# A fused GNN, attention and MoE kernel: order of the projection, the rank sums and the expert search within a turn

## The chip, the cores and the metric
One core of a Trainium2 chip. The metric is the time of one execution on the device in microseconds (us), the median of several runs. The core has five engines with queues of their own: PE (TensorE, matmuls and turns by matmul), DVE (VectorE), ACT (ScalarE), POOL (GpSimd, which also issues the indirect DMAs) and SP (SyncE, which issues the plain DMAs). They wait for one another through semaphores only.

## The reference
128 batches of 128 tokens with 128 features; adj is 128x128 per batch. `_layernorm` has no weights.

```python
def gnn(x, adj, eps, W1, b1, rms_weight, W2, b2):      # hidden width 512
    agg = eps * x + einsum('bnm,bmd->bnd', adj, x)
    h = silu(rmsnorm(agg @ W1 + b1, rms_weight))
    return h @ W2 + b2

def ffn(x, ...):                       # attention, then a mixture of experts
    h = rmsnorm(x, ln1_w)
    q, k, v = h @ wq.T, h @ wk.T, h @ wv.T     # 4 heads, 2 of keys and values, width 32
    q, k = rope(q), rope(k)
    att = softmax(causal(q @ k.T / sqrt(32)))
    x = x + (att @ v) @ wo.T
    flat = rmsnorm(x, ln2_w)
    probs = softmax(flat @ router_w.T)         # 8 experts
    tp, ti = top_k(probs, 2); tp = tp / (tp.sum() + 1e-9)
    for e in range(8):
        hh = silu(flat @ w1[e].T) * (flat @ w3[e].T)
        out = out + weights[:, e:e + 1] * (hh @ w2[e].T)
    return x + out

x = x + gnn(layernorm(x), adj, ...)
x = x + ffn(layernorm(x), ...)
```

## The kernel before, in words
Two stages. The **attention stage** does the GNN, the attention, the router and the sorting of the rows by expert, for groups of 4 batches (32 groups, 512 token columns each). The **expert stage** then takes 270 tiles of 128 rows, sorted by expert, through the experts and adds them to the output. The change touches the attention stage only.

The attention stage is a pipeline written out by hand. `pipelined` (L246) takes for each engine a list of pairs (stage, step): in turn i a step with stage A works on group i, B on i − 1, C on i − 2, D on i − 3, Z on i + 1 and Y on i + 2. A small letter only hands a step that group's number, for its waits. The lists are each engine's order of work; turns 4 to 29 run in a hardware loop, the others are written out, and the three turns after the last group have lists of their own. So one turn of PE holds parts of three groups:

- stage A, the GNN of group i: `aggregate` (bank pa2, copied to `agg` by ACT's `agg_out`), `gram_aggregate` (pa0) with DVE's `gram_product`, `mean_square` (four columns, read by DVE's `ms_out`), `spread` (the scale of each row laid out over a bank, pb2, copied to `rrms_cols` by ACT's `rrms_out`), `hidden_1` and `hidden_2` (four chunks of 128x512, alternately in pa0 and pa1, scaled by DVE's `scale_hid` and taken through SiLU by ACT's `silus`), `gnn_out` (added to x by DVE's `x1_half`).
- stage B, the attention up to the scores: `hn_turn`, `keys`, `queries`, `values` (pb0, copied to `v` by ACT's `v_out`; the router's share is in the same matmul), `masks` and `scores` (pb1 to pb4). DVE rotates keys and queries (`ropes_k`, `ropes_q`, `q_sum`) and takes the maxima of the scores (`maxes_1`, `maxes_2`).
- stage C: `probs_turn_1` and `probs_turn_2` turn the probabilities by matmul, DVE and ACT copy them out, `attend` makes the attended values (pb0 before), `rsum_turn` the inverse sums, DVE's `yT_out` multiplies both, `project` applies wo (pa1 and pa2), DVE's `x2_out` adds the residual and makes the router's logits. `choose` on DVE finds the eight logits in order (MAX), their distance to the greatest, their places (MAX_INDEX, which is a MATCH_VALUE_LOAD and a FIND_INDEX8 in the profile), and marks the two chosen experts. `ranks` on PE counts with 14 small matmuls how many rows stand ahead of each in its list (pb0), and `ranked` on DVE makes the row's place of it.
- stage D: `gates` and `slots` on DVE, and on POOL `sums_out` (x plus x2, L413) and eight indirect DMAs that scatter the rows to their lists.

The bank pb0 is shared by values, attended values and rank sums, which is why `values` waits for `yT_done`, `attend` for `ranked_done` and `ranks` for `v_done`. `hidden_1` waits with its second chunk for `logits_done`, since DVE reads the projection out of pa1:

```python
                for n in range(2):
                    if n and c is not None:
                        pe.wait_ge(S("logits_done"), c + 1)
                    pe.matmul(pa[n][:], w1g[:, cols(n)], agg[:], start=True, stop=True).then_inc(S("hid_psum"), 1)
```

## Time and profile before
| what | value |
|---|---|
| median of 3 runs | 1393.7 us (1393.68 to 1393.77) |
| the profiled execution | 1398.17 us |
| its span, first to last instruction | 1396.3 us |
| mean granted PE clock over the span | 0.98 |
| busy over the whole span: PE, ACT, POOL, DVE | 94%, 79%, 74%, 68% |
| attention stage, expert stage | up to about 800 us, from about 800 us |

A row of a timeline reads: start in us, how long it took in all, the engine, the line in the kernel before, the operation, what it writes <- what it reads, and how many instructions stand in the row (xN); in brackets how long the engine was idle before it and what ended that. Tiles of one name and different number (pa0, pa1) show as one. Consecutive instructions of an engine overlap by some 0.1 us in the records, so a step's share of the engine's time is best taken from one start to the next.

### The profile page before, as it was taken

How to read it: one execution, taken by the hardware profiler on the slowest of the kernel's cores; microseconds unless marked ns; L12 is line 12 of the kernel's file. 1: busy time of each engine (PE TensorE's matmuls, PEld its weight loads, DVE VectorE, ACT ScalarE, POOL GpSimd, SP SyncE). 2: the span in 40 equal slices, each digit the busy share in tenths (PEclk: the TensorE clock that was granted, in tenths of full speed). 3: DMA queues.
4: the chain of work that ended last, by engine and by line, in shares of the span. 5: the costliest groups of instructions: out<-in, count | busy, mean ns of one | idle time of the engine just before them, and what ended most of it. 6: DMA issues, size and time to landing. Idle time of an engine off the chain costs nothing.

```text
span 1396.3 us, 43923 instructions
## 1 busy us (share of the span) xinstructions
PE 1314.2 (94%) x11268; PEld 1094.1 (78%) x11301; DVE 943.1 (68%) x3210; ACT 1096.3 (79%) x2987; POOL 1030.5 (74%) x1178
## 2 busy tenths in 40 slices
PE   6999999999999999999998299999999999999996
PEld 4676666666666676766665199999999999999996
DVE  4789899999898999998988344444444444444443
ACT  2798989898988898989898277777777777777774
POOL 3378888888877888888886657777777677777775
PEclk9999999999999999999999599999999999999998
DMA  2721111111111112111111244444444544444443
GB/s 103 243 61 62 53 61 53 63 51 63 51 63 44 66 49 65 55 61 53 61 40 38 70 60 62 64 61 61 64 62 63 75 61 62 63 62 61 61 64 37
DMA packets 124181, 89.88 MB, mean 64 GB/s; under 512 B 17264, under 2 KB 111088, under 8 KB 123888
## 3 DMA queue, kind: packets, MB, share of 16 engines
q0 software_dynamic: 47072, 35.03, 18.3%
q1 hardware_dynamic: 76208, 53.23, 13.1%
q10 hardware_dynamic: 864, 1.19, 0.2%
q8 instruction: 15, 0.25, 0.1%
q14 instruction: 22, 0.18, 0.0%
HBM read 41.75 MB, written 47.64 MB: 64 GB/s over the span
## 4 chain that ended last, share of the span: by engine, by line
PE 59%; DVE 17%; issue 12%; POOL 4%; ACT 3%; SPq 2%; DVEq 1%; DMA 1%; ACTq 0%; POOLq 0%
PE pb L1347 13%; PE pb L1352 12%; PE pa L1360 6%; PE pb L1360 6%; PE pb L1240 4%; DVE neg_max L930 3%; DVE hid L818 3%; PE pb L1288 2%; PE pb L1235 2%; PE pa L1369 2%; PE pa L1175 2%; PE pa L1186 2%; POOL sorted L509 2%; PE pb L1249 2%; ACT probs L609 1%
## 5 line engine op out<-in xcount | busy, mean ns | idle before, releaser
L534 POOL DMA_INDIRECT out<-rope_q,token x270 | 420.1, 1556 | 167.9 <-issue 125.9
L697 ACT ACTIVATE hid<-w13e,attention_pack 128x768 f32 x270 | 252.4, 935 | 137.8 <-issue 132.8
L1097 DVE TENSOR_TENSOR probsT<-pb,probsT 128x384 f32<-128x384 f32 x270 | 150.5, 557 | 285.0 <-ACT probsT L712 269.7
L509 POOL DMA_INDIRECT sorted<-rows,slot x248 | 248.7, 1003 | 88.8 <-issue 86.5
L1347 PE MATMUL pb<-tokT,hid 128*128 128x128 f32 x1620 | 229.7, 278 | 1.2 <-ACT tokT L704 1.0
L1352 PE MATMUL pb<-tokT,hid 128*128 128x128 f32 x1620 | 226.2, 276 | 0.0
L1347 PEld LDWEIGHTS pb<-tokT,hid 128*128 128x128 f32 x1620 | 203.6, 193 | 6.2 <-issue 2.2
L1352 PEld LDWEIGHTS pb<-tokT,hid 128*128 128x128 f32 x1620 | 203.9, 193 | 0.0
L609 ACT ACTIVATE probs<-pb,neg_max 128x128 f32<-128x128 f32 x512 | 182.2, 405 | 0.4
L712 ACT ACTIVATE probsT<-pb 128x384 f32<-128x384 f32 x270 | 127.2, 471 | 2.2 <-PE pb L1347 2.2
L609 ACT ACTIVATION_READ_ACCUMULATOR probs<-pb,neg_max 128x1 f32 x512 | 125.4, 245 | 0.0
L1219 PEld LDWEIGHTS pa<-gnn_pack,hid 128*128 128x128 f32 x1024 | 116.7, 192 | 8.9 <-ACT hid L579 8.9
L1219 PE MATMUL pa<-gnn_pack,hid 128*128 128x128 f32 x1024 | 122.8, 278 | 0.6 <-ACT hid L579 0.6
L579 ACT ACTIVATE hid<-hid,gnn_pack 128x512 f32<-128x512 f32 x128 | 86.7, 715 | 40.8 <-DVE hid L818 40.7
L1360 PE MATMUL pa<-w2e,probsT 128*128 x810 | 112.7, 275 | 0.7 <-DVE probsT L1097 0.6
L1360 PE MATMUL pb<-w2e,probsT 128*128 x810 | 112.5, 275 | 0.0
L1360 PEld LDWEIGHTS pa<-w2e,probsT 128*128 128x128 f32 x810 | 101.1, 192 | 1.1 <-issue 1.1
L1360 PEld LDWEIGHTS pb<-w2e,probsT 128*128 128x128 f32 x810 | 101.1, 192 | 0.0
L818 DVE SCALAR_TENSOR_TENSOR hid<-pa,early_pack,rrms_cols 128x512 f32<-128x512 f32 x128 | 92.9, 745 | 8.2 <-ACT rrms_cols L574 5.1
L704 ACT COPY tokT<-pa 128x128 f32<-128x128 f32 x270 | 71.6, 265 | 26.5 <-PE pa L1369 8.6
L1272 PEld LDWEIGHTS pb<-early_pack,probs 128*128 128x128 f32 x512 | 57.0, 143 | 41.0 <-ACT probs L609 41.0
L1272 PE MATMUL pb<-early_pack,probs 128*128 128x128 f32 x512 | 76.5, 283 | 8.0 <-ACT probs L609 8.0
(207 smaller groups left out, 2716.6 us busy)
## 6 DMA issues: line engine op xcount, KB each, us to landing
probs<-sorted SPq DMA_DIRECT2D x270, 66.0 KB, 2.0
xs<-in_x SPq DMA_DIRECT2D x32, 256.0 KB, 2.6
adj_in<-in_adj SPq DMA_DIRECT2D x32, 256.0 KB, 2.9
out<-xs SPq DMA_DIRECT2D x32, 256.0 KB, 2.2
out<-rope_q,token POOLq DMA_INDIRECT x270, 3.3
sorted<-rows,slot POOLq DMA_INDIRECT x248, 2.3
w13e<-in_w13e SPq DMA_DIRECT2D x1, 3072.0 KB, 12.8
out<-zero_rows SPq DMA_DIRECT2D x1, 2048.0 KB, 22.1
```

What stands on the lines that cost most here:

```text
L509: pool.indirect_dma_start(t["sorted"][:], bass.IndirectOffsetOnAxis(ap=slot_of(d)[:, n, k:k + 1], axis=0), rows_of(d)[:, n, :], None).then ...
L534: pool.indirect_dma_start(t["out"][:], bass.IndirectOffsetOnAxis(ap=token[:, u:u + 1], axis=0), expert_out[:, u, :], None, compute_op=ALU. ...
L609: last = act.activation(probs[:, h, n * 128:(n + 1) * 128], pb[1 + h][:, n * 128:(n + 1) * 128], ACT.Exp, bias=neg_max[:, h, n:n + 1], acc ...
L697: act.activation(w13[:, u % 2, :], w13e[:, bass.ds(expert, 1), :].rearrange("p e n -> p (e n)"), ACT.Copy, scale=norm2[:, 0:1]).then_inc(S ...
L712: act.activation(act_g[:, u % 2, :], pb[u % 2][:, 0:HID_WIDE], ACT.Silu).then_inc(S("g_done"), 1)
L818: dve.scalar_tensor_tensor(hid[:, c, :], pa[c % 2][:], b1g[:, c:c + 1], rrms_cols[:], ALU.add, ALU.mult).then_inc(S("scaled_done"), 1)
L1097: dve.tensor_tensor(hhT[:, u % 2, :], pb[2 + u % 2][:, 0:HID_WIDE], act_g[:, u % 2, :], ALU.mult).then_inc(S("hh_done"), 1)
L1219: last = pe.matmul(pa[n // 2][:, cols(n % 2)], hid[:, c, cols(n)], w2g[:, c, :], start=False, stop=(n % 2 == 1 and c == GNN_CHUNKS - 1))
L1272: last = pe.transpose(pb[1 + h][:, cols(n)], probs[:, h, cols(n)], ident[:])
L1347: last = pe.matmul(pb[u % 2][:, cols(c)], w13[:, u % 2, cols(c)], tokT[:, u % 2, :], start=True, stop=True)
L1352: last = pe.matmul(pb[2 + u % 2][:, cols(c)], w13[:, u % 2, cols(HID_CHUNKS + c)], tokT[:, u % 2, :], start=True, stop=True)
L1360: last = pe.matmul((pb[4], pa[2])[u % 2][:, 0:DIM], hhT[:, u % 2, cols(c)], w2e[:, bass.ds(e, 1), c, :].rearrange("p e n -> p (e n)"), sta ...
```

## The change
Nothing is computed otherwise, and each engine executes the same instructions. Three orders change, and two banks:

- PE: `values` now stands between `keys` and `queries`, `project` ahead of `spread`, and `ranks` becomes a step of stage D, behind `gram_aggregate` of the next turn.
- DVE: `ranked` becomes a step of stage D too, ahead of `gates`. `choose` is cut in two: the maxima of the logits and their distances stay, and `choose_experts` (places and marks) comes behind the maxima of the scores.
- ACT: `rrms_out` comes behind `v_out` and `silu_table`.
- `attend` writes to pa2, the aggregate's bank, `mean_square` to pa1. The waits follow: `values` waits for `ranked_done` of group i − 3, `attend` for `logits_done`, `ranks` for `v_done`.
- Behind the last group, `ranks_left` and `ranked_left` do what the steady turns now leave to the next one.

```diff
--- before.py
+++ after.py
@@ -673,8 +673,8 @@
                 act.activation(numer8[:], exponents[:], ACT.Exp).then_inc(S("numer_done"), 1)
 
             pipelined(act, [("C", exps_1), ("A", agg_out), ("C", exps_2), ("C", probsT_out), ("C", rsum_widen), ("B", hnT_out),
-                            ("D", numerators), ("D", flat_out), ("C", rsumT_out), ("C", ln2_out), ("Z", norm_1), ("A", rrms_out), ("B", v_out),
-                            ("A", silu_table), ("C", x2_squares), ("A", silus_1), ("A", silus_2)],
+                            ("D", numerators), ("D", flat_out), ("C", rsumT_out), ("C", ln2_out), ("Z", norm_1), ("B", v_out), ("A", silu_table),
+                            ("A", rrms_out), ("C", x2_squares), ("A", silus_1), ("A", silus_2)],
                       [("C", exps_1), ("C", exps_2), ("C", probsT_out_2), ("C", rsum_widen), ("C", probsT_out_3),
                        ("B", hnT_out), ("D", numerators), ("D", flat_out), ("C", rsumT_out), ("C", ln2_out), ("B", v_out),
                        ("C", x2_squares)], once={1: other_weights})
@@ -806,7 +806,7 @@
             def ms_out(a):
                 dve.wait_ge(S("ms_psum"), a + 1)
                 dve.wait_ge(S("ms_done"), a)
-                dve.tensor_scalar(ms[:], pa[2][:, 0:PER_GROUP], ms_least[:, 0:1], ms_base[:, 0:1], ALU.max, ALU.add
+                dve.tensor_scalar(ms[:], pa[1][:, 0:PER_GROUP], ms_least[:, 0:1], ms_base[:, 0:1], ALU.max, ALU.add
                                   ).then_inc(S("ms_done"), 1)
 
             def scale_hid(a, lo, hi):
@@ -958,12 +958,11 @@
                 dve.wait_ge(S("y_psum"), c + 1)
                 dve.wait_ge(S("rsumT_done"), c + 1)
                 dve.wait_ge(S("wo_psum"), c)
-                dve.tensor_tensor(yT[:], pb[0][:], rsumT[:], ALU.mult).then_inc(S("yT_done"), 1)
+                dve.tensor_tensor(yT[:], pa[2][:], rsumT[:], ALU.mult).then_inc(S("yT_done"), 1)
 
             def choose(d):
 
                 dve.wait_ge(S("logits_done"), d + 1)
-                dve.wait_ge(S("ranked_done"), d)
                 dve.sem_inc(S("logits_seen"), 1)
                 for n in range(PER_GROUP):
                     last = dve.max(sorted8[:, n, :], logits[:, n, :])
@@ -973,6 +972,11 @@
                 dve.tensor_tensor(under_max[:], sorted8[:],
                                   sorted8[:, :, 0:1].to_broadcast([128, PER_GROUP, EXPERTS]), ALU.subtract
                                   ).then_inc(S("under_max_done"), 1)
+
+            def choose_experts(d):
+                dve.wait_ge(S("ranked_done"), d)
+                dve.wait_ge(S("under_max_done"), d + 1)
+                dve.sem_inc(S("largest_seen"), 1)
                 for n in range(PER_GROUP):
                     dve.max_index(order8[:, n, :], sorted8[:, n, :], logits[:, n, :]).then_inc(S("order_done"), 1)
                 dve.wait_ge(S("order_done"), 4 * d + 4)
@@ -1052,16 +1056,20 @@
                 link(dve.tensor_reduce(local_f[:], past[:], X_AXIS, ALU.add))
                 link(dve.tensor_tensor(local_f[:], tile_no[:], local_f[:], ALU.subtract))
 
-            middle = [("D", gates), ("D", slots), ("A", ms_out), ("C", yT_out), ("B", ropes_k),
+            def ranked_left(d):
+                if d == GROUPS - 3:
+                    ranked(d)
+
+            middle = [("D", ranked), ("D", gates), ("D", slots), ("A", ms_out), ("C", yT_out), ("B", ropes_k),
                       ("B", ropes_q), ("C", x2_out), ("A", scale_hid_0), ("B", q_sum), ("A", scale_hid_1), ("C", choose),
-                      ("A", scale_hid_2), ("C", ranked), ("B", maxes_1), ("B", maxes_2), ("A", x1_first), ("Y", stats_1_ahead),
+                      ("A", scale_hid_2), ("B", maxes_1), ("B", maxes_2), ("C", choose_experts), ("A", x1_first), ("Y", stats_1_ahead),
                       ("A", stats_2_first), ("A", x1_second), ("A", aggregates_2_first), ("A", stats_2_second),
                       ("Y", aggregates_1_ahead)]
             head = [("C", probsT_out_0), ("B", norm_2), ("C", sums_inverse), ("C", probsT_out_1), ("A", gram_product)]
             pipelined(dve, head + middle,
-                      [("C", probsT_out_0), ("B", norm_2), ("C", sums_inverse), ("C", probsT_out_1),
+                      [("D", ranked_left), ("C", probsT_out_0), ("B", norm_2), ("C", sums_inverse), ("C", probsT_out_1),
                        ("D", slots), ("D", gates), ("C", yT_out), ("B", ropes_k), ("B", ropes_q), ("B", q_sum),
-                       ("C", x2_out), ("B", maxes_1), ("C", choose), ("B", maxes_2), ("C", ranked)],
+                       ("C", x2_out), ("B", maxes_1), ("C", choose), ("C", choose_experts), ("B", maxes_2), ("C", ranked)],
                       once={0: gram_weights, 1: routing_tables, GROUPS + 2: first_tables},
                       first_steps=head + [("Z", stats_1_now)] + middle)
 
@@ -1183,7 +1191,7 @@
             def mean_square(a):
                 pe.wait_ge(S("gram_product_done"), a + 1)
                 for n in range(PER_GROUP):
-                    last = pe.matmul(pa[2][:, n:n + 1], agg_gram[:, cols(n)], ones[:, 0:1], start=True, stop=True)
+                    last = pe.matmul(pa[1][:, n:n + 1], agg_gram[:, cols(n)], ones[:, 0:1], start=True, stop=True)
                 last.then_inc(S("ms_psum"), 1)
 
             def spread(a):
@@ -1240,11 +1248,11 @@
                     pe.matmul(pb[3 + n][:], w[:].rearrange("p h d -> p (h d)"), hnT[:], start=True,
                               stop=True).then_inc(S("qk_psum"), 1)
 
-            def values(b, c):
+            def values(b, d):
                 pe.wait_ge(S("wo_wr_done"), 1)
-                if c is not None:
-
-                    pe.wait_ge(S("yT_done"), c + 1)
+                if d is not None:
+
+                    pe.wait_ge(S("ranked_done"), d + 1)
                 for n in range(PER_GROUP):
                     last = pe.matmul(pb[0][:, VALUES * n:VALUES * (n + 1)], hnT[:, cols(n)], wv_wr, start=True, stop=True)
                 last.then_inc(S("v_psum"), 1)
@@ -1282,10 +1290,10 @@
                 pe.wait_ge(S("pT_done"), 2 * c + 2)
                 pe.wait_ge(S("pT_last_done"), 2 * c + 2)
                 pe.wait_ge(S("v_done"), c + 1)
-                pe.wait_ge(S("ranked_done"), c)
+                pe.wait_ge(S("logits_done"), c)
                 for n in range(PER_GROUP):
                     for h in range(HEADS):
-                        last = pe.matmul(pb[0][32 * h:32 * h + 32, cols(n)], v[:, n, (h % KV_HEADS) * HEAD_DIM:(h % KV_HEADS + 1) * HEAD_DIM],
+                        last = pe.matmul(pa[2][32 * h:32 * h + 32, cols(n)], v[:, n, (h % KV_HEADS) * HEAD_DIM:(h % KV_HEADS + 1) * HEAD_DIM],
                                          probsT[:, h, cols(n)], start=True, stop=True)
                 last.then_inc(S("y_psum"), 1)
 
@@ -1299,13 +1307,11 @@
                                         ident[:])
                 last.then_inc(S("rsumT_psum"), 1)
 
-            def ranks(d, b):
+            def ranks(d):
 
                 pe.wait_ge(S("chosen_done"), d + 1)
                 pe.wait_ge(S("ranked_done"), d)
-                if b is not None:
-
-                    pe.wait_ge(S("v_done"), b + 1)
+                pe.wait_ge(S("v_done"), min(d + 2, GROUPS) if isinstance(d, int) else d + 2)
                 of = [chosen[:, n, :, :].rearrange("p k e -> p (k e)") for n in range(PER_GROUP)]
                 for n in range(PER_GROUP + 1):
                     out = pb[0][:, LISTS * n:LISTS * (n + 1)]
@@ -1314,14 +1320,18 @@
                         last = pe.matmul(out, rows_of[:], ones_of, start=(m == 0), stop=(m == len(terms) - 1))
                 last.then_inc(S("rank_psum"), 1)
 
-            pipelined(pe, [("Ac", aggregate), ("C", probs_turn_1), ("A", gram_aggregate), ("C", probs_turn_2),
+            def ranks_left(d):
+                if d == GROUPS - 3:
+                    ranks(d)
+
+            pipelined(pe, [("Ac", aggregate), ("C", probs_turn_1), ("A", gram_aggregate), ("D", ranks), ("C", probs_turn_2),
                            ("Bc", hn_turn), ("C", attend), ("Ca", rsum_turn), ("A", mean_square),
-                           ("B", keys), ("B", queries), ("A", spread), ("Bc", values), ("Ca", project),
-                           ("Ac", hidden_1), ("Ba", masks), ("A", hidden_2), ("Cb", ranks), ("B", scores),
+                           ("B", keys), ("Bd", values), ("B", queries), ("Ca", project), ("A", spread),
+                           ("Ac", hidden_1), ("Ba", masks), ("A", hidden_2), ("B", scores),
                            ("A", gnn_out)],
-                      [("C", probs_turn_1), ("C", probs_turn_2), ("Bc", hn_turn), ("Ca", rsum_turn), ("C", attend),
-                       ("B", keys), ("B", queries), ("Bc", values), ("Ca", project), ("Ba", masks), ("B", scores),
-                       ("Cb", ranks)], once={0: gram_weights, 1: other_weights})
+                      [("D", ranks_left), ("C", probs_turn_1), ("C", probs_turn_2), ("Bc", hn_turn), ("Ca", rsum_turn), ("C", attend),
+                       ("B", keys), ("B", queries), ("Bd", values), ("Ca", project), ("Ba", masks), ("B", scores),
+                       ("C", ranks)], once={0: gram_weights, 1: other_weights})
 
 
             pe.wait_ge(S("over_done"), 1)
```

The order on **PE** within a turn, from the last turned head to the scores, before (L1175 projection, L1193 spread, L1249 values, L1240 queries, L1314 rank sums, L1264 scores):

```order
L1272 MATMUL pb<-early_pack,probs 128x128 x4
L1230 MATMUL pb<-early_pack,hn 128x128 x4
L1288 MATMUL pb<-probsT,v 32x128 x16
L1298 MATMUL pa<-early_pack,rsum_wide 128x128 x4
L1186 MATMUL pa<-ones,agg_gram 128x1 x4
L1235 MATMUL pb<-hnT,wk 128x512
L1240 MATMUL pb<-hnT,attention_pack 128x512
L1240 MATMUL pb<-hnT,wq_rot 128x512
L1193 MATMUL pb<-early_pack,rrms 128x128 x4
L1249 MATMUL pb<-attention_pack,hnT 128x72 x4
L1175 MATMUL pa<-attention_pack,yT 128x136 x4
L1204 MATMUL pa<-agg,gnn_pack 128x512 x2
```

and in the changed kernel from the keys to the scores (L1257 values, L1183 projection, L1201 spread, L1272 scores):

```order
L1243 MATMUL pb<-hnT,wk 128x512
L1257 MATMUL pb<-attention_pack,hnT 128x72 x4
L1248 MATMUL pb<-hnT,attention_pack 128x512
L1248 MATMUL pb<-hnT,wq_rot 128x512
L1183 MATMUL pa<-attention_pack,yT 128x136 x4
L1201 MATMUL pb<-early_pack,rrms 128x128 x4
L1212 MATMUL pa<-agg,gnn_pack 128x512 x2
L1265 MATMUL pb<-mask_rows,ident_bf 128x512 x4
L1217 MATMUL pa<-agg,gnn_pack 128x512 x2
L1272 MATMUL pb<-kT,rope_q 128x128 x16
```

The projection follows the queries, the spread follows the projection, and no rank sum is left ahead of the scores.

The order on **DVE** from the first hidden scaling to the residual of the GNN, as one piece of the difference (L818 hidden scalings, L930 maxima of the scores):

```order
 L923 TENSOR_TENSOR rope_q<-rope_q 128x512
 L818 SCALAR_TENSOR_TENSOR hid<-pa,early_pack,rrms_cols 128x512
-L969 MAX sorted<-logits 128x8 x4
-L973 TENSOR_TENSOR under_max<-sorted 128x32
-L977 MAX_INDEX order<-sorted,logits 128x8 x4
-L981 TENSOR_TENSOR chosen<-routing_pack,order 128x64
+L968 MAX sorted<-logits 128x8 x4
+L972 TENSOR_TENSOR under_max<-sorted 128x32
 L818 SCALAR_TENSOR_TENSOR hid<-pa,early_pack,rrms_cols 128x512 x2
-L1005 TENSOR_TENSOR rank<-pb,list_end 128x64
```

The search leaves the place ahead of the last two hidden scalings. The head of the next turn on DVE in the changed kernel (L803 product with the gram, L1009 to L1018 the ranked steps, L992 and L993 the gates):

```order
L943 COPY probsT<-pb 128x512
L803 SCALAR_TENSOR_TENSOR agg_gram<-pa,gram_b,agg 128x512
L1009 TENSOR_TENSOR rank<-pb,list_end 128x64
L1013 TENSOR_TENSOR rank<-rank,chosen 128x64
L1014 TENSOR_TENSOR list_end<-list_end,pb 128x16
L1018 TENSOR_REDUCE slot_f<-rank 128x8
L992 TENSOR_REDUCE gate_sums<-numer 128x4
L993 TENSOR_TENSOR gate_sums<-numer 128x4
```

The four ranked steps stand between the product and the gates, where before nothing stood; the gates' order within is the same.

## Rows read from the trace of the kernel before
**Rows 1.** Busy time by engine, 100 to 400 us: us busy (instructions), granted clock, DMA.
```profile
100.00:400.00 300.00, 289.18 (x2484) 204.55 (x2497) 272.31 (x951) 272.34 (x885) 247.96 (x365) 1.00 0.18 58
```

**Rows 2.** Timeline of ACT, one turn: start, us, instruction, idle before.
```profile
350.94 0.64 ACT L561 COPY agg<-pa 128x512 f32<-128x512 f32 x1
...
361.64 1.28 ACT L584 ACT_TABLE_LOAD   x1
...
374.00 0.66 ACT L561 COPY agg<-pa 128x512 f32<-128x512 f32 x1
```

**Rows 3.** Timeline of PE in the same turn.
```profile
353.05 0.66 PE L1272 MATMUL pb<-early_pack,probs 128*128 128x128 f32 x4 [0.21 <-ACT probs L609]
...
354.77 1.08 PE L1288 MATMUL pb<-probsT,v 128*32 128x128 f32 x32 [0.27 <-issue]
...
359.74 0.60 PE L1193 MATMUL pb<-early_pack,rrms 128*128 128x128 f32 x4
360.18 1.01 PE L1249 MATMUL pb<-attention_pack,hnT 128*128 128x72 f32 x8
361.02 1.14 PE L1175 MATMUL pa<-attention_pack,yT 128*128 128x136 f32 x8
362.00 1.02 PE L1204 MATMUL pa<-agg,gnn_pack 128*128 128x512 f32 x2
363.17 1.12 PE L1204 MATMUL pa<-agg,gnn_pack 128*128 128x512 f32 x2
364.35 0.81 PE L1257 MATMUL pb<-mask_rows,ident_bf 128*128 128x512 bf16 x3
365.00 1.88 PE L1209 MATMUL pa<-agg,gnn_pack 128*128 128x512 f32 x4
366.72 0.17 PE L1314 MATMUL pb<-chosen,before_bf 128*128 128x16 bf16 x1
...
367.14 1.17 PE L1264 MATMUL pb<-kT,rope_q 32*128 32x128 f32 x32
```

**Rows 4.** Timeline of DVE, the same turn and the head of the next.
```profile
355.54 0.19 DVE L988 TENSOR_REDUCE gate_sums<-numer 128x4 f32<-128x32 f32 x1 [0.47 <-ACT numer L673]
355.65 0.79 DVE L989 TENSOR_TENSOR gate_sums<-numer 128x4 f32<-128x4 f32 x1
...
362.20 0.56 DVE L882 TENSOR_TENSOR x<-pa,ln 128x384 f32<-128x384 f32 x1 [0.54 <-PE pa L1175]
...
365.60 0.08 DVE L977 MATCH_VALUE_LOAD order<-sorted,logits 128x8 f32 x1
...
366.41 1.40 DVE L818 SCALAR_TENSOR_TENSOR hid<-pa,early_pack,rrms_cols 128x512 f32<-128x512 f32 x2
367.73 0.22 DVE L1005 TENSOR_TENSOR rank<-pb,list_end 128x64 f32<-128x64 f32 x1
...
368.52 2.48 DVE L930 TENSOR_REDUCE neg_max<-pb 128x4 f32<-128x512 f32 x4
...
372.04 0.47 DVE L846 BATCH_NORM_STATS2 stats<-xs 128x6 f32 x2
372.61 0.42 DVE L834 TENSOR_TENSOR xs<-pa,xs 128x256 f32 x1
...
376.86 0.62 DVE L943 COPY probsT<-pb 128x512 f32<-128x512 f32 x1
```

**Rows 5.** Timeline of POOL in the same turn.
```profile
355.14 1.27 POOL L413 TENSOR_TENSOR xs<-xs,x 128x512 f32 x1
...
360.36 1.00 POOL L464 TENSOR_TENSOR ln_rstd<-var,minus_half 128x4 f32<-128x4 f32 x1
...
363.25 0.24 POOL L473 TENSOR_TENSOR ln_logits<-v,ratio 128x32 f32<-128x32 f32 x1 [0.24 <-DVE logits L887]
```

**Rows 6.** Busy time by engine in the slowest turn, columns as in rows 1.
```profile
420.13:447.62 27.49, 25.53 (x194) 17.98 (x192) 21.61 (x75) 21.38 (x70) 20.31 (x30) 0.88 0.15 51
```

**Rows 7.** DVE's comparison at L981: min/median/max ns, first and last start.
```profile
L981 DVE TENSOR_TENSOR chosen<-routing_pack,order x32: 224/224/1296, 66.5 to 780.7; 128x64 bf16<-128x64 f32 x32
```

## The prediction
> **What bounds the kernel now.** I read the busy times of the attention stage first, since the diff touches that stage only: from 100 to 400 us PE is busy for 96%, DVE and ACT for 91%, POOL for 83%, at full clock [rows 1]. Four engines near full: a share tells nothing here, the turn has to be followed. One turn handles one group. ACT's copy of the aggregate starts at 350.94 and again at 374.00 [rows 2]: a turn of **23.06 us**. With 32 groups there are 31 such intervals; I leave the first two to the filling and count 29.
>
> The timelines of PE and DVE then give the loop that closes the turn. DVE's second copy of turned probabilities ends at 377.48 (376.86 + 0.62), one turn earlier at 354.42; PE goes on at 354.77 with the attended values and runs through keys, queries, spread, values and projection to 362.16 (361.02 + 1.14): 7.39 us without a stop [rows 3, 4]. DVE had waited 0.54 us for this projection; it starts on the residual at 362.20, and the copy of the next turn ends at 377.48: 15.28 us [rows 4]. With 0.04 and 0.35 for the two hand-overs this is 23.06, the whole turn. So **PE up to the projection, and DVE from the residual onward**, make the turn. Beside that loop PE loses time in the hidden layer: its first two chunks start 1.17 apart (362.00, 363.17), where the four matmuls of the last two take 1.72, 0.86 a chunk [rows 3]: 0.31 us of waiting for the logits. And it stands 0.21 us for ACT's exponentials before the last turned head, and 0.27 before the attended values [rows 3]. POOL waits once in its turn, 0.24 us, for the logits [rows 5].
>
> **The change part by part.** The steps moved are the same instructions in the same number. Three queues (PE, DVE, ACT) get another order, POOL and SP none, and no DMA is added.
>
> *Projection ahead of the spread, values ahead of the queries.* The spread is 0.44 us of PE (359.74 to 360.18), and the projection, with DVE's wait, moves that much earlier; values and queries both stay ahead of it. Counted from attended values at 354.77, the projection ends at 361.72. DVE is ready at 361.66 (362.20 less 0.54), so its wait shrinks to some 0.1. The residual and the logits take 0.92 (from 362.20 until 0.05 before the chunk that waits for them starts, 363.17 [rows 3]): done at 362.68. The second chunk of the hidden layer is due at 362.86 and waits no longer: 0.31 less. Some 0.10 more should go: the chunk that waited and the four masks take 1.83 (363.17 to 365.00), where a chunk takes 0.86 and three masks 0.65, four 0.87 [rows 3]. The queries end 0.84 later (the values' time), at about 360.7; DVE reads the second at about 361.0, so nothing is held.
>
> *Rank sums into the next turn.* PE loses 0.42 us between hidden layer and scores (366.72 to 367.14). They go behind the gram product, where 0.21 and 0.27 of standing are at hand: nothing; without that cover 0.42. On DVE the four ranked steps, 0.79 us (367.73 to 368.52), leave the stretch ahead of the maxima for the place behind the gram product's use (355.07), where DVE idles 0.47 and then has an addition of 4 elements that takes 0.79 [rows 4], ending at 356.44, with POOL's sum of x (355.14 + 1.27 = 356.41) [rows 5]. If the gates can wait for that end anyhow, 355.07 + 0.79 = 355.86 still leaves them in time: nothing. If not, the price is the first rival's.
>
> *Attended values in the aggregate's bank, mean squares in the hidden layer's.* No instruction more; the new wait is for logits of a turn ago. Nothing. *The copy of the row scales behind v and the table load on ACT.* It starts 1.28 us and a bit later, about 362.3 for 360.4 [rows 2], ends by 362.9, and its readers (DVE's first scaling, the masks) are due at 362.9 and 363.7. Nothing, with 0.1 us to spare; up to 0.1 if not.
>
> *Search of places behind the maxima.* The four searches and the comparison take 0.81 us (365.60 to 366.41) [rows 4]. They leave the stretch before the third hidden scaling and come to lie behind the maxima, on DVE's way to the turn's end: **+0.81 there**, hidden by nothing.
>
> **The sum.** The old loop falls to 23.06 − 0.44 − 0.79 = 21.83 plus new waits. What closes the turn instead is PE from the attended values to the end of the scores, and DVE from the first maximum. PE: 354.77 to 368.31 (367.14 + 1.17) is 13.54, less 0.42, 0.31 and 0.10: 12.71. DVE: 368.52 to 377.48 is 8.96, plus 0.81, less 0.10 that it stands for the second half of the GNN output (372.51 to 372.61, PE being ahead by then): 9.67 [rows 4]. Hand-overs 0.35 and 0.04. Sum 22.77. I take **22.80**; ends 22.67 (such a start-up of PE gone in a second place) and 22.97 (0.10 kept in both stretches). Gain 0.26 x 29 = 7.5 us. Filling and tail I cost at nothing: there the ranked steps of the last full turn come first in the next, +0.79 on DVE, which was 0.79 earlier.
>
> The profiled execution took 1398.17 (span 1396.3), 4.5 over the median of 1393.7. One of its turns takes 27.49 us, at a granted clock of 0.88 [rows 6]; those 4.4 us above 23.06 are its own. The sum therefore goes by the median: 1393.7 − 7.5 = **1386.2 us**.
>
> **The rivals.** *The hold.* The addition of 4 elements ends with POOL's sum of x [rows 4, 5], and one comparison on DVE, the last of its line, started beside such a sum and took 1296 ns for its usual 224 [rows 7]. Both read two tiles of SBUF. The multiplication of rank and chosen is of that kind, and it would start at about 355.3, just behind the start of POOL's sum. Held, it ends at 356.44; what is left of ranked, and the gates, follow instead of lying beside it, and DVE comes to the mean squares some 0.37 late: it is ready for the residual at 362.03, the logits are done at 362.95, PE waits 0.15 for them and may pay the 0.10 of a start-up. Turn 22.92 to 23.02, time 1389.6 to 1392.5, say **1391.0**. For it: the two starts lie 0.1 to 0.2 us apart. Against: the same, since a little lead of DVE turns it round, and the forecast has 0.1 us to spare even then.
> The Trainium skill, "SBUF — State Buffer", section "SBUF: two separate sides", calls the port pair that the two engines share an exclusive lock: of a Vector instruction with two SBUF inputs and a GpSimd instruction that reads SBUF, the one that starts first has it for its whole length. By that rule this rival happens wherever POOL is first, and the trace agrees [rows 4, 5, 7].
>
> *POOL closes the turn.* All but 0.24 us of its turn is its own work and issue. If nothing of that shrinks, its turn is 22.82 plus the sequencer's 0.05: 22.87, **1388.2**. Against: some of it is such holds, which move with DVE.
>
> *Slower.* The search adds 0.81 to DVE's end in any case and is paid for only by scores that come earlier. If DVE is ready for the residual L later than 361.76 (the forecast's start), the turn is 22.77 + (L − 0.12) + 0.10, and passes 23.06 at **L = 0.31**. The hold alone gives 0.27. If POOL's power of 1.00 us (L464) gets in ahead of a half of kT on top, L is up to 1.3; at 0.8 the turn is 23.55, the time 1393.7 + 14.2 = **1407.9**. Against: in this trace that power starts late, at 360.36, when the keys' rotations are through [rows 5].
>
> *More.* At 22.67 a turn: 1393.7 − 11.3 = **1382.4**.
>
> **How the numbers follow.** Forecast 0.55, hold 0.15, POOL 0.10, more 0.10, slower 0.10. The range, 1382.3 to 1391.5, takes in all but the slower case and the far edge of the hold. A measurement of this kernel tells 0.2%, 2.8 us, from no change; the bound, 1390.9, cuts the hold in two. Faster: 0.55 + 0.10 + 0.10 + 0.05, less 0.02 for a forecast that is mis-sized: 0.78; same 0.12; slower 0.10.
>
> **What would show it.** The copies of the aggregate 22.8 us apart. PE with no gap from the attended values to the scores, the second chunk of the hidden layer 0.86 behind the first, the rank sums ahead of the last turned head. DVE waiting where it did not, 0.3 us each before the first scaling and the first maximum. If the multiplication of rank and chosen takes over 0.8 us in most turns, the hold is there; if the second chunk then starts late, it costs time. I am wrong if PE's stretch to the scores is not shorter by 0.8, or if DVE runs through from the residual to the maxima.

## The result, and the profile after

| what | before | changed |
|---|---|---|
| median of 6 runs each | 1393.72 us | 1382.53 us |
| lowest to highest | 1393.53 to 1396.76 | 1381.74 to 1386.58 |
| ratio, 95% interval | | 0.9922, 0.9909 to 0.9934 |
| profiled execution, span | 1398.17, 1396.3 us | 1386.58, 1384.8 us |

The change makes the kernel faster by 11.2 us, 0.8%. The forecast was 1386.2, with a range of 1382.3 to 1391.5: the direction was right, the forecast gain of 7.5 us too small by 3.7, and the measured time lies only 0.2 us inside the lower end of the range. First the busy times of the attention stage, then of the slowest turn, which is again the 19th interval (columns as in rows 1):

```profile
100.00:400.00 300.00, 289.57 (x2555) 208.75 (x2556) 275.51 (x966) 280.62 (x899) 249.97 (x374) 1.00 0.18 58
414.33:442.85 28.52, 26.84 (x195) 19.02 (x192) 21.30 (x74) 21.56 (x71) 20.29 (x30) 0.82 0.15 50
```

The shares of PE, DVE and ACT rose a little against [rows 1], as more turns fit into the same 300 us. The one turn of 28.52 us has a granted clock of 0.82, as [rows 6] has 0.88; it is 5.85 us over the others and no effect of the order: a kernel of the same order with one wait more (the first experiment below) has 23.58 us there, at a granted clock of 1.00. One steady turn, by the timeline of ACT:

```profile
346.36 0.66 ACT L561 COPY agg<-pa 128x512 f32<-128x512 f32 x1
...
355.76 0.38 ACT L601 COPY v<-pb 128x288 f32<-128x288 f32 x1
356.16 1.28 ACT L584 ACT_TABLE_LOAD   x1
...
357.79 0.58 ACT L574 COPY rrms_cols<-pb 128x512 f32<-128x512 f32 x1
...
369.03 0.65 ACT L561 COPY agg<-pa 128x512 f32<-128x512 f32 x1
```

From 346.36 to 369.03 is **22.67 us**, where [rows 2] gave 23.06. Over the 29 intervals behind the first two the mean, without the slow turn's surplus, is 22.66 after and 23.04 before (22.656 and 23.044): 0.388 × 29 = 11.3 us, as much as the whole measured difference. The timeline of PE in the same turn:

```profile
349.73 0.65 PE L1238 MATMUL pb<-early_pack,hn 128*128 128x128 f32 x4 [0.61 <-DVE hn L895]
350.36 1.08 PE L1296 MATMUL pa<-probsT,v 128*32 128x128 f32 x32
...
356.23 1.09 PE L1183 MATMUL pa<-attention_pack,yT 128*128 128x136 f32 x8
357.15 0.60 PE L1201 MATMUL pb<-early_pack,rrms 128*128 128x128 f32 x4
357.59 1.88 PE L1212 MATMUL pa<-agg,gnn_pack 128*128 128x512 f32 x4
359.31 1.03 PE L1265 MATMUL pb<-mask_rows,ident_bf 128*128 128x512 bf16 x4
360.17 1.88 PE L1217 MATMUL pa<-agg,gnn_pack 128*128 128x512 f32 x4
361.98 1.17 PE L1272 MATMUL pb<-kT,rope_q 32*128 32x128 f32 x32
```

PE no longer stands between the attended values and the end of the scores. The two chunks of the hidden layer that [rows 3] shows 1.17 apart are one row of 1.88 here. The timeline of DVE:

```profile
349.68 0.62 DVE L943 COPY probsT<-pb 128x512 f32<-128x512 f32 x1
350.23 0.73 DVE L803 SCALAR_TENSOR_TENSOR agg_gram<-pa,gram_b,agg 128x512 f32<-128x512 f32 x1
350.88 0.21 DVE L1009 TENSOR_TENSOR rank<-pb,list_end 128x64 f32<-128x64 f32 x1
351.12 0.83 DVE L1013 TENSOR_TENSOR rank<-rank,chosen 128x64 f32<-128x64 f32 x1
...
357.35 0.56 DVE L882 TENSOR_TENSOR x<-pa,ln 128x384 f32<-128x384 f32 x1
...
358.76 0.75 DVE L818 SCALAR_TENSOR_TENSOR hid<-pa,early_pack,rrms_cols 128x512 f32<-128x512 f32 x1 [0.49 <-PE pa L1212]
...
363.32 2.48 DVE L930 TENSOR_REDUCE neg_max<-pb 128x4 f32<-128x512 f32 x4 [0.48 <-PE pb L1272]
365.72 0.08 DVE L981 MATCH_VALUE_LOAD order<-sorted,logits 128x8 f32 x1
...
372.32 0.63 DVE L943 COPY probsT<-pb 128x512 f32<-128x512 f32 x1
```

The 0.54 before the residual in [rows 4] is gone; two waits have come, 0.49 before the first hidden scaling and 0.48 before the maxima. The loop that closes the turn now runs over PE to the scores and over DVE from the maxima. Its four pieces, before and after (each counted the same way):

| piece | before | forecast | after |
|---|---|---|---|
| PE, attended values to end of scores | 13.54 | 12.71 | 12.79 (350.36 to 363.15) |
| scores to first maximum | 0.21 | 0.04 | 0.17 (to 363.32) |
| DVE, maxima to second copy's end | 8.96 | 9.67 | 9.63 (to 372.95) |
| that copy to the attended values (the hand-over) | 0.35 | 0.35 | 0.06 (350.30 to 350.36) |
| sum | 23.06 | 22.77 | 22.65 (usual distance of the aggregate's copies 22.67; single turns differ by up to 0.1) |

So the loop was found, and the piece that made the forecast too small is the last: 0.29 us of hand-over that I had taken as fixed. Where it went is the first question below.

The timeline of POOL bears on the other thing that I had feared, the hold (a DVE step that takes until POOL's sum of x ends):

```profile
350.59 1.28 POOL L413 TENSOR_TENSOR xs<-xs,x 128x512 f32 x1
```

The sum ends at 351.87, DVE's multiplication (L1013, 0.83 us) at 351.95. Still DVE reaches the residual in time.

### The profile page after: what moved, and what is told of

Its sections match the earlier page's. It is cut to its first block, busy times and chain, and to the rows that moved or that the text cites. A ratio compares the mean times of both kernels' runs of the same rounds, so it can differ in the third digit from the quotient of the medians.

```text
span 1384.8 us, 43986 instructions
## 1 busy us (share of the span) xinstructions
PE 1305.2 (94%) x11300; PEld 1093.8 (79%) x11301; DVE 940.5 (68%) x3210; ACT 1103.6 (80%) x2987; POOL 1026.1 (74%) x1178
## 3 DMA queue, kind: packets, MB, share of 16 engines
q10 hardware_dynamic: 864, 1.19, 0.2%
## 4 chain that ended last, share of the span: by engine, by line
PE 45%; POOL 36%; issue 11%; SPq 2%; DVE 2%; DMA 1%; ACT 1%; POOLq 1%; DVEq 0%; ACTq 0%
POOL sorted L509 15%; PE pb L1357 13%; PE pb L1362 12%; PE pa L1370 6%; PE pb L1370 6%; POOL ln_rstd L464 3%; POOL xs L413 2%; POOL rstd L454 2%; PE pa L1379 2%; POOL rrms L485 2%; POOL rstd L422 2%; POOL adj_eps L408 2%; POOL rrms L429 1%; SPq L314 1%; POOL out L534 1%
## 5 line engine op out<-in xcount | busy, mean ns | idle before, releaser
L509 POOL DMA_INDIRECT sorted<-rows,slot x248 | 241.6, 974 | 86.2 <-issue 83.9
L579 ACT ACTIVATE hid<-hid,gnn_pack 128x512 f32<-128x512 f32 x128 | 91.9, 718 | 29.1 <-DVE hid L818 25.2
L818 DVE SCALAR_TENSOR_TENSOR hid<-pa,early_pack,rrms_cols 128x512 f32<-128x512 f32 x128 | 95.9, 750 | 24.7 <-PE pa L1212 12.7
L930 DVE TENSOR_REDUCE neg_max<-pb 128x4 f32<-128x512 f32 x128 | 79.6, 683 | 15.5 <-PE pb L1272 15.5
L1379 PE MATMUL pa<-early_pack,probs 128*128 128x128 f32 x270 | 74.0, 274 | 6.2 <-DMA probs<-sorted 6.2
```

Source lines behind the costliest of these rows:

```text
L509: pool.indirect_dma_start(t["sorted"][:], bass.IndirectOffsetOnAxis(ap=slot_of(d)[:, n, k:k + 1], axis=0), rows_of(d)[:, n, :], None).then ...
L818: dve.scalar_tensor_tensor(hid[:, c, :], pa[c % 2][:], b1g[:, c:c + 1], rrms_cols[:], ALU.add, ALU.mult).then_inc(S("scaled_done"), 1)
L1379: pe.transpose(pa[u % 2][:, 0:128], tile_in[:, u, 0:DIM], ident[:]).then_inc(S("tokT_psum"), 1)
```

## The experiments

All were timed in five rounds against the kernel before on the same chip. "Turn" is the usual (median) distance of two copies of the aggregate; "behind the attended values" counts from PE's first matmul of the attended values of the same turn. Theory at the start: the last search and the shorter PE path make the loop of the table. Open were the hand-over, what each part of the change brings, and whether the hold costs.

**A wait more ahead of the attended values** (changed kernel).

```diff
                 pe.wait_ge(S("logits_done"), c)
+                if not isinstance(c, int) or c > 1:
+                    pe.wait_ge(S("ranked_done"), c - 1)
```

> The changed kernel, in which the attended values on PE wait once more for the ranked steps, of a count that was reached a turn earlier. My theory: the turn (22.67 us) is closed by PE from the attended values to the scores and DVE from the maxima to the copy of turned probabilities, and the hand-over between them is 0.06 us instead of the 0.35 I forecast because the last of the four waits now stands on the weight load itself; a further wait brings a sequencer instruction back behind it. Then the hand-over is 0.25 to 0.35 again in the looped turns, a turn 22.9 to 22.95, and the time 6 to 8 us above the changed kernel's (1389 to 1390). Rival: the hand-over is short because ACT's copy of turned probabilities now comes 0.5 us before DVE's, and the number of waits does not matter: turn and time as in the changed kernel, within 1 us.

Measured 1382.12 us, ratio 0.9918 (0.9905 to 0.9932), turn 22.65, hand-over 0.06 as in the changed kernel. My theory missed, and the rival's number came. But the run does not do what I meant it to: in the trace PE's sequencer still has two wait instructions there, the new wait sharing one with `pT_last_done` (L1295), and the wait that ends last still sits on the weight load. So it shows only that a further wait of this kind costs nothing. It left open whether ACT's copy, which now comes earlier, is the reason; see "The hand-over" below.

**New banks and waits alone** (kernel before; mean squares to pa1 at L809 and L1186, attended values to pa2 at L961 and L1288, and their waits).

```diff
-                    pe.wait_ge(S("yT_done"), c + 1)
+                    pe.wait_ge(S("ranked_done"), c)
...
-                pe.wait_ge(S("ranked_done"), c)
+                pe.wait_ge(S("logits_done"), c)
```

> The kernel before with the new banks and their waits alone (attended values in the aggregate's bank, mean squares in the hidden layer's, the attended values waiting for old logits instead of ranked steps); every order as before. My theory: what the change gained beyond the forecast came with the wait that was replaced, so the hand-over falls from 0.35 to about 0.06, the turn from 23.06 to 22.8 and the time by 6 to 8 us to about 1387. Rival, ACT's earlier copy: here both copies still end together, so the hand-over stays at 0.35 and the time at 1393.7.

Measured 1393.62 us, ratio 1.0005 (0.9995 to 1.0015), turn 23.08, hand-over 0.34. Banks bring nothing; they only make the new order possible. My theory, that the hand-over falls with the wait that was replaced, missed as well.

**Projection back behind the spread** (changed kernel, otherwise untouched).

```diff
-                           ("B", keys), ("Bd", values), ("B", queries), ("Ca", project), ("A", spread),
+                           ("B", keys), ("Bd", values), ("B", queries), ("A", spread), ("Ca", project),
```

> The changed kernel with only the projection back behind the spread (keys, values, queries, spread, projection). The projection ends 0.44 later, DVE's residual starts some 0.4 later, the logits are done about 0.25 after the second hidden chunk is due, and PE pays 0.1 of start-up. My theory: a turn of 23.0 to 23.05, a time 10 us above the changed kernel's, about 1392.5. Rival, the delay is taken up by the waits that DVE has before the first scaling (0.49) and the maxima (0.48): a turn within 0.1 of 22.67, 1382 to 1385.

Measured 1394.97 us, ratio 0.9999 (0.9989 to 1.0009), turn 23.07: the whole gain is gone with this one swap. The timeline of PE:

```profile
356.23 1.08 PE L1296 MATMUL pa<-probsT,v 128*32 128x128 f32 x32
...
362.10 0.60 PE L1201 MATMUL pb<-early_pack,rrms 128*128 128x128 f32 x4
362.53 1.09 PE L1183 MATMUL pa<-attention_pack,yT 128*128 128x136 f32 x8
363.46 1.02 PE L1212 MATMUL pa<-agg,gnn_pack 128*128 128x512 f32 x2
364.64 1.13 PE L1212 MATMUL pa<-agg,gnn_pack 128*128 128x512 f32 x2 [0.15 <-DVE logits L887]
...
368.27 1.17 PE L1272 MATMUL pb<-kT,rope_q 32*128 32x128 f32 x32
```

The second hidden chunk starts 1.18 behind the first again, and the scores end at 369.44, 13.21 after the attended values (12.79 in the changed kernel). These 0.42 us are the 0.40 of the turn: PE ahead of the scores is on the path, as the theory had it.

**Projection ahead of the spread alone** (kernel before with the new banks, PE's keys, values, queries, projection, spread, and ACT's new order; ranks, ranked and search stay).

```diff
-                           ("B", keys), ("B", queries), ("A", spread), ("Bc", values), ("Ca", project),
+                           ("B", keys), ("Bc", values), ("B", queries), ("Ca", project), ("A", spread),
```

> The kernel before with the new banks, PE's new order of values, queries, projection and spread, and ACT's new place for the row scales' copy; rank sums, ranked steps and search as before. My theory: alone, the projection's lead only moves DVE's wait from the residual to the first hidden scaling (0.5 us there), because the first hidden chunk comes no earlier; DVE's stretch from that scaling on is as long as before, so the turn stays at 23.06 to 23.1 and the time at the kernel before's (ratio 0.998 to 1.002). Rival, the parts add up: the second chunk's wait of 0.31 goes and the turn falls by 0.3 to 0.4, 9 to 12 us less.

Measured 1393.04 us, ratio 0.9986 (0.9977 to 0.9995), turn 23.08. Timeline of DVE:

```profile
362.33 0.56 DVE L882 TENSOR_TENSOR x<-pa,ln 128x384 f32<-128x384 f32 x1
...
363.73 0.75 DVE L818 SCALAR_TENSOR_TENSOR hid<-pa,early_pack,rrms_cols 128x512 f32<-128x512 f32 x1 [0.49 <-PE pa L1204]
```

The residual waits only 0.10, too little for a bracket here, and starts 7.00 after the attended values (355.33) for 7.43 before; the first scaling then waits 0.49 and starts 8.40 after them, where it started 8.39 after them before. The projection and the spread both stand ahead of the hidden layer, so their order cannot bring the hidden layer forward; the wait only changes its place. The ratio lies 0.14% under 1, some 2 us, which are not in the turns; 1.3 of them are in the stretch behind the last group (670.9 for 672.2).

**Ranks, ranked and search back in their own turn** (changed kernel; banks, projection and ACT's order stay).

```diff
-            middle = [("D", ranked), ("D", gates), ("D", slots), ("A", ms_out), ("C", yT_out), ("B", ropes_k),
-                       ("B", ropes_q), ("C", x2_out), ("A", scale_hid_0), ("B", q_sum), ("A", scale_hid_1), ("C", choose),
-                       ("A", scale_hid_2), ("B", maxes_1), ("B", maxes_2), ("C", choose_experts), ("A", x1_first), ("Y", stats_1_ahead),
+            middle = [("D", gates), ("D", slots), ("A", ms_out), ("C", yT_out), ("B", ropes_k),
+                       ("B", ropes_q), ("C", x2_out), ("A", scale_hid_0), ("B", q_sum), ("A", scale_hid_1), ("C", choose), ("C", choose_experts),
+                       ("A", scale_hid_2), ("C", ranked), ("B", maxes_1), ("B", maxes_2), ("A", x1_first), ("Y", stats_1_ahead),
...
-            pipelined(pe, [("Ac", aggregate), ("C", probs_turn_1), ("A", gram_aggregate), ("D", ranks), ("C", probs_turn_2),
+            pipelined(pe, [("Ac", aggregate), ("C", probs_turn_1), ("A", gram_aggregate), ("C", probs_turn_2),
...
-                           ("Ac", hidden_1), ("Ba", masks), ("A", hidden_2), ("B", scores),
+                           ("Ac", hidden_1), ("Ba", masks), ("A", hidden_2), ("C", ranks), ("B", scores),
```

> The changed kernel with the rank sums, the ranked steps and the search of places back in their own turn and order (banks and projection as changed). PE has 0.42 us more ahead of the scores; on DVE 0.81 goes from behind the maxima to ahead of the third scaling and 0.79 from the turn's head to ahead of the maxima, which then start at about 1.0 us later against the attended values, with 8.84 instead of 9.65 behind them. My theory: a turn of 22.8 to 22.9, a time 4 to 7 us above the changed kernel's (1387 to 1389). Rival, these two moves carry the whole gain: a turn of 23.06 and 1393.7.

Measured 1398.62 us, ratio 1.0033 (1.0021 to 1.0045), turn 23.30. My number was 10 us too low, and my rival's 5. It is the order of the run before it, and 0.22 a turn slower still: the step of the maxima is cut in two here, with waits and a count between the halves. From the start of the distances (L972) to that of `chosen` (L985) it takes 1.00 us, in the other 0.78, 0.22 more. And the hand-over was 0.35 again (0.34 to 0.37), which my sum did not have.

**Spread ahead of values and projection** (changed kernel, PE alone).

```diff
-                           ("B", keys), ("Bd", values), ("B", queries), ("Ca", project), ("A", spread),
+                           ("B", keys), ("B", queries), ("A", spread), ("Bd", values), ("Ca", project),
```

> The changed kernel with PE's order of keys, queries, spread, values, projection as before. The projection comes 0.44 us later; the logits are then done some 0.33 after the second hidden chunk is due, and PE pays 0.1 of start-up on top. My theory: a turn of 23.0 to 23.1, and a time 10 to 12 us above the changed kernel's (about 1393). Rival, POOL closes the turn of the changed kernel: the delay is taken up in part, a turn of 22.8, 4 us above.

Measured 1397.78 us, ratio 1.0027 (1.0016 to 1.0037), turn 23.23, 0.13 over the upper end of my theory. I had left out that ACT's order is tied to the early values: v now comes late, the table load and the copy of the row scales follow it, and DVE's first scaling waits 0.73 for that copy (L574).

**ACT's row scales back ahead of v** (changed kernel, ACT alone).

```diff
-                            ("D", numerators), ("D", flat_out), ("C", rsumT_out), ("C", ln2_out), ("Z", norm_1), ("B", v_out), ("A", silu_table),
-                            ("A", rrms_out), ("C", x2_squares), ("A", silus_1), ("A", silus_2)],
+                            ("D", numerators), ("D", flat_out), ("C", rsumT_out), ("C", ln2_out), ("Z", norm_1), ("A", rrms_out), ("B", v_out), ("A", silu_table),
+                            ("C", x2_squares), ("A", silus_1), ("A", silus_2)],
```

> The changed kernel with ACT's copy of the row scales back ahead of v and the table load. I had costed that swap at nothing. Theory now: with the spread behind the projection the copy waits for it until 357.79 in the turn shown, and v, the load and the squares come behind that wait, 1.9 us later than now; the SiLUs start late and the last ends some 0.8 later, so ACT closes the turn at 23.2 to 23.4: 15 to 20 us above the changed kernel's, 1398 to 1402. Rival, ACT's 1.2 us of idle time before the third SiLU cover it: no change, 1382.3.

Measured 1389.55 us, ratio 0.9957 (0.9945 to 0.9969), turn 22.86. The timeline of ACT:

```profile
360.35 0.58 ACT L574 COPY rrms_cols<-pb 128x512 f32<-128x512 f32 x1 [1.69 <-PE pb L1201]
360.83 0.41 ACT L601 COPY v<-pb 128x288 f32<-128x288 f32 x1
361.26 1.28 ACT L584 ACT_TABLE_LOAD   x1
```

ACT stands 1.69 us for the late spread with v and the table load queued behind it, and its SiLUs end late, so that PE waits 0.60 for them ahead of the GNN output (0.17 in the changed kernel). That far my theory was right. But this wait does not lengthen the turn: DVE adds the GNN output 3.29 us behind the first maximum, as in the changed kernel. What comes late is the residual, 7.23 behind the attended values for 6.99, and with it the end of the scores, 13.00 for 12.80. The rows of DVE and POOL:

```profile
353.69 1.18 DVE L1013 TENSOR_TENSOR rank<-rank,chosen 128x64 f32<-128x64 f32 x1
...
360.15 0.55 DVE L882 TENSOR_TENSOR x<-pa,ln 128x384 f32<-128x384 f32 x1
```
```profile
353.51 1.27 POOL L413 TENSOR_TENSOR xs<-xs,x 128x512 f32 x1
...
362.16 1.44 POOL L509 DMA_INDIRECT sorted<-rows,slot  x1 [0.53 <-issue]
```

POOL's sum starts 0.59 behind the attended values for 0.23, so the hold of the multiplication is 1.18 us for 0.83, and DVE is late by it. POOL waits for no other engine in these turns, and the first of its eight scatters takes 1.44 for 1.05. It starts from the late v: at 109.8 us POOL waits 0.16 for it (L473), and from there on POOL has no wait left. So this run is the prediction's hold and its rival "POOL closes the turn" (22.87) together, and I had expected neither here. The price is +0.19 a turn, a third of my 0.5 to 0.7. The swap of ACT's steps, which the prediction costs at nothing, is a condition of the gain.

**POOL's sum of x behind the first power** (changed kernel).

```diff
-            pipelined(pool, [("D", tokens_step), ("D", sums_out), ("Z", rstd_1), ("A", rrms_1),
+            pipelined(pool, [("D", tokens_step), ("Z", rstd_1), ("D", sums_out), ("A", rrms_1),
```

> The changed kernel with POOL's sum of x and x2 (1.27 us) one step later, behind the three steps that make the first norm's scales. The multiplication of rank and chosen on DVE, held to 0.84 us by that sum in the changed kernel, is then free (0.23), and DVE reaches the mean squares up to 0.5 earlier, where it has to wait for PE instead. My theory: the hold lies beside PE's way from the attended values and costs nothing, so freeing it gives nothing: the turn stays within 0.05 of 22.67 and the time within 2 us of the changed kernel's (ratio 0.991 to 0.994). Rival, the hold costs what the first rival of the prediction said, 0.15 to 0.25 a turn: 4 to 7 us less.

Measured 1385.82 us, ratio 0.9940 (0.9924 to 0.9956); turns of 22.65 and 23.0 in alternation. The multiplication at L1013, over its 32 groups, in the changed kernel (first) and here (second):

```profile
L1013 DVE TENSOR_TENSOR rank<-rank,chosen x32: 224/842/1278, 78.8 to 772.4; 128x64 f32<-128x64 f32 x32
```
```profile
L1013 DVE TENSOR_TENSOR rank<-rank,chosen x32: 224/225/1287, 78.8 to 773.3; 128x64 f32<-128x64 f32 x32
```

The hold is there in most turns (median 842 ns for 224) and this order removes it. The turns of 22.65 are like the changed kernel's: DVE waits 0.32 for the mean squares instead, and the residual starts 7.00 behind the attended values. So in the changed kernel the hold costs nothing. But the time is 3.3 us over the changed kernel's, outside my 2, and the turns of 23.0 show why: the same sum of POOL now meets another DVE step.

```profile
354.00 1.24 DVE L1026 CAST slot<-slot_f 128x8 int32<-128x8 f32 x1
...
359.33 0.55 DVE L882 TENSOR_TENSOR x<-pa,ln 128x384 f32<-128x384 f32 x1
```
```profile
353.94 1.27 POOL L413 TENSOR_TENSOR xs<-xs,x 128x512 f32 x1
```

The cast takes 0.16 in the changed kernel. Here the residual starts 7.35 behind the attended values for 7.00, the scores end 13.12 for 12.80, and the turn is 0.35 longer. That POOL waits for DVE in these turns, 0.29 for the mean squares (L429) and 0.46 for the logits (L473), is a consequence.

**0.27 us of DVE work ahead of the mean squares** (changed kernel; nobody reads the result of the memset).

```diff
-            middle = [("D", ranked), ("D", gates), ("D", slots), ("A", ms_out), ("C", yT_out), ("B", ropes_k),
+            def idle(a):
+                dve.memset(late[:], 0.0)
+
+            middle = [("D", ranked), ("D", gates), ("D", slots), ("A", idle), ("A", ms_out), ("C", yT_out), ("B", ropes_k),
```

> The changed kernel with one instruction more on DVE, a fill of 128x256 that nobody reads, between the places and the mean squares, so that DVE is later there by what it takes (0.2 to 0.3 us). My theory: the logits are ready about 0.1 us ahead of the second hidden chunk that waits for them, so all beyond 0.1 comes out in the turn, and 0.1 of start-up on top: a turn of 22.8 to 22.95, 4 to 8 us more than the changed kernel's. Rival, DVE's waits of 0.49 before the first scaling and 0.48 before the maxima cover it: no change.

Measured 1385.02 us, ratio 0.9930 (0.9917 to 0.9943), turn 22.79, +0.12. Timeline of DVE:

```profile
354.71 0.27 DVE L1065 MEMSET late<- 128x256 f32 x1
...
354.92 0.68 DVE L962 TENSOR_TENSOR yT<-pa,rsumT 128x512 f32<-128x512 f32 x1
...
358.92 0.56 DVE L883 TENSOR_TENSOR x<-pa,ln 128x384 f32<-128x384 f32 x1
...
368.29 0.42 DVE L835 TENSOR_TENSOR xs<-pa,xs 128x256 f32 x1
```

The run does not test what I meant it to. The fill takes 0.27, but the mean squares behind it 0.10 for 0.28, so `yT` starts only 0.07 later (2.99 behind the attended values for 2.92), and the residual starts as in the changed kernel (7.00 for 6.99), as do the first scaling (8.40) and the first maximum (12.96). The 0.12 appears behind the search, where DVE adds the GNN output 16.36 behind the attended values for 16.25; why, I can't say.

What a late DVE costs is shown by other runs. With `yT` at 3.05 (every second turn of the search behind the last scaling, below) the residual still starts at 7.00, at 3.25 it starts at 7.21, at 3.27 (ACT's row scales back) at 7.23, at 3.37 (the run above) at 7.35. So the changed kernel has some 0.1 us to spare, and all beyond arrives: residuals late by 0.21, 0.23 and 0.35 end the scores 0.18, 0.20 and 0.32 later. It is the slope that the slower rival rests on.

**The search ahead of the third scaling** (changed kernel).

```diff
-                       ("B", ropes_q), ("C", x2_out), ("A", scale_hid_0), ("B", q_sum), ("A", scale_hid_1), ("C", choose),
-                       ("A", scale_hid_2), ("B", maxes_1), ("B", maxes_2), ("C", choose_experts), ("A", x1_first), ("Y", stats_1_ahead),
+                       ("B", ropes_q), ("C", x2_out), ("A", scale_hid_0), ("B", q_sum), ("A", scale_hid_1), ("C", choose), ("C", choose_experts),
+                       ("A", scale_hid_2), ("B", maxes_1), ("B", maxes_2), ("A", x1_first), ("Y", stats_1_ahead),
```

> The changed kernel with the search of places back ahead of the third hidden scaling; rank sums and ranked steps stay in the next turn. My theory: on DVE 0.81 us leaves the stretch behind the maxima and some 0.3 comes in ahead of them, so DVE's loop would fall below the measured turn; but the last SiLU ends 0.8 later, ACT's exponentials and its copy of turned probabilities with it, which then ends at the attended values' date, so that ACT closes the turn at about 22.85 instead of 22.67: 5 us above the changed kernel's 1382.3, 1387. Rival, the search's move is itself the gain (its 0.81 counts in full ahead of the hidden scaling): a turn of 23.06 or more, 1393 or more. Second rival, ACT has room left: a turn at or below 22.67.

Measured 1393.24 us, ratio 0.9981 (0.9972 to 0.9989), turn 23.01. I had expected 1387. The last two scalings come late, ACT's last SiLUs wait 1.48 for them, PE 0.47 for the SiLUs, and DVE 0.62 for the GNN output (L834).

**The search between the last scaling and the maxima** (changed kernel).

```diff
-                       ("A", scale_hid_2), ("B", maxes_1), ("B", maxes_2), ("C", choose_experts), ("A", x1_first), ("Y", stats_1_ahead),
+                       ("A", scale_hid_2), ("C", choose_experts), ("B", maxes_1), ("B", maxes_2), ("A", x1_first), ("Y", stats_1_ahead),
```

> The changed kernel with the search of places one step earlier: behind the last hidden scaling and ahead of the maxima, where DVE waits 0.48 us for the scores. DVE's stretch from the maxima loses 0.81, and the maxima start 0.3 later: 0.5 less for that loop. My theory: the time falls, but only until POOL closes the turn, whose one wait (before the first power of the second norm) is 0.13 us: a turn of 22.54, 3.8 us under the changed kernel, 1378.5. Rival, POOL's work shrinks with it, since a third of a us of it is holds: 22.2, 1369. Second rival, POOL closes the turn already: no change, 1382.3.

Measured **1378.21 us**, ratio 0.9880 (0.9863 to 0.9896), turn 22.40. Timeline of DVE:

```profile
381.02 1.61 DVE L818 SCALAR_TENSOR_TENSOR hid<-pa,early_pack,rrms_cols 128x512 f32<-128x512 f32 x2
382.55 0.08 DVE L981 MATCH_VALUE_LOAD order<-sorted,logits 128x8 f32 x1
...
383.36 2.48 DVE L930 TENSOR_REDUCE neg_max<-pb 128x4 f32<-128x512 f32 x4
```

The 0.48 in which DVE stood for the scores takes in the search. Of its 0.81 us only the rest lies on the path. Between two attended values the turns alternate here, 22.22 and 22.54; in the longer ones the multiplication at L1013 is held for 1.19 us and the residual starts 0.21 later.

**The same without one step of POOL** (the run before; the factor 1/128 of the mean squares goes into ACT's squares, POOL's multiplication at L480 is left out; the output differs by rounding only).

```diff
-                pool.tensor_tensor(ms2[:], ss2[:], dim_inv[:], ALU.mult).then_inc(S("ms2_scaled"), 1)
-                pool.wait_ge(S("ms2_scaled"), c + 1)
-                pool.tensor_tensor(ms2[:], ms2[:], rms_eps[:], ALU.add).then_inc(S("ms2_done"), 1)
+                pool.tensor_tensor(ms2[:], ss2[:], rms_eps[:], ALU.add).then_inc(S("ms2_done"), 1)
```

> The kernel with the search ahead of the maxima (the best so far, a turn of 22.40), and one instruction less on POOL: the squares are scaled by 1/128 where ACT sums them, so POOL's multiplication by 1/128 (0.28 us from its start to the next) goes. The output is the same but for rounding. My theory: there POOL has no wait left and closes the turn; it falls by some 0.1 to 0.28, to 22.12 to 22.3, 3 to 8 us less than the kernel it starts from (1378.2), since DVE's loop is close behind (it waits 0.29 before the first scaling). Rival, DVE and PE close the turn there: no change.

Measured **1371.14 us**, ratio 0.9846 (0.9824 to 0.9869), turn 22.21. In the run before POOL waits for no other engine in its turn; one small step less, 0.27 us of POOL from its start to the next, shortens the turn by 0.19. The turns no longer alternate: all have 22.21 to 22.22, the residual at 7.00 and a hold of 0.89. So POOL, and what it holds up on DVE, closes the turn there. This is the fastest version of the study.

## The hand-over

PE's rows of weight loads tell what released them. Those of the attended values, in the kernel before (first) and the changed one (second):

```profile
354.74 0.84 PEld L1288 LDWEIGHTS pb<-probsT,v 128*32 128x32 f32 x32 [0.48 <-issue]
```
```profile
350.36 0.81 PEld L1296 LDWEIGHTS pa<-probsT,v 128*32 128x32 f32 x32 [0.21 <-DVE probsT L943]
```

Before, DVE's copy ended at 354.42 and ACT's at 354.37; the load came 0.32 later, released by nothing but PE's own issue. After, it comes 0.05 behind DVE's copy. The instructions of PE's sequencer between the last turn of hn and the attended values show the difference (waits in brackets):

```
before
L1282 register arithmetic
L1283 wait                 [pT_last_done]
L1284 register arithmetic  [pT_done]
L1285 wait                 [ranked_done]
L1288 MATMUL               [v_done]

changed
L1290 register arithmetic
L1292 wait                 [v_done]
L1293 wait                 [logits_done, pT_last_done]
L1296 MATMUL               [pT_done]
```

The wait for `v_done` is against group + 1. Before, that number is computed here (L1284), so the waits for the two copies, which end last, stand ahead of three more instructions; PE's sequencer shows them at 354.42, 354.57 and 354.66. In the changed kernel `ranks` needs the same number earlier in the turn, for its own new wait; here it is at hand, the waits long satisfied come first, and the matmul itself carries the wait for DVE's copy.

All 14 kernels fit. The four with the arithmetic between the waits (before, new banks alone, projection alone, ranks back) have a hand-over of 0.34 to 0.37; the ten without have 0.05 to 0.10, among them three (search ahead of the third scaling, ACT's row scales back, one POOL step less) whose ACT copy ends as close ahead of DVE's as before, 0.01 to 0.06 us. So the short hand-over does not need the earlier copy of ACT, other than I had believed after the first run.

It has a part in the long one, though. In the long turn near 425 us ACT's copy ends well ahead of DVE's in the same four kernels (0.6 to 1.3 us), with the same instructions. PE's weight loads, DVE's copy and ACT's copy in the kernel before:

```profile
425.07 0.97 PEld L1288 LDWEIGHTS pb<-probsT,v 128*32 128x32 f32 x25 [0.37 <-issue]
```
```profile
424.23 0.63 DVE L943 COPY probsT<-pb 128x512 f32<-128x512 f32 x1
```
```profile
422.99 0.58 ACT L628 COPY probsT<-pb 128x512 f32<-128x512 f32 x1 [0.33 <-PE pb L1272]
```

There the hand-over is 0.24 in all four. So, worked out from these turns, some 0.18 of the 0.29 is the wait for DVE's copy standing on L1284 and not on the matmul, and some 0.11 that ACT's copy ends just before DVE's and its wait stands ahead of that one. A kernel that differs in the instructions alone was not run: that they are the cause is read from the traces of 14 kernels, not from a test of its own.

## Why the prediction was right or wrong

There is a second way to cut the turn, at the start of DVE's first hidden scaling. In all kernels but one it comes 8.40 us after the attended values, and two numbers are left (usual values of the steady turns):

| kernel | attended values to first scaling | DVE, first scaling to second copy's end | hand-over | turn |
|---|---|---|---|---|
| before | 8.39 | 14.32 | 0.35 | 23.06 |
| projection alone | 8.40 | 14.32 | 0.35 | 23.08 |
| ranks, ranked, search back | 8.40 | 14.52 | 0.37 | 23.30 |
| projection back | 8.40 | 14.61 | 0.06 | 23.07 |
| spread ahead of values | 9.08 | 14.09 | 0.06 | 23.23 |
| ACT's row scales back | 8.40 | 14.40 | 0.06 | 22.86 |
| search ahead of third scaling | 8.40 | 14.52 | 0.08 | 23.01 |
| **changed** | 8.40 | 14.21 | 0.06 | 22.67 |
| search behind last scaling, in alternation | 8.40 | 13.73 and 14.09 | 0.09 and 0.05 | 22.22 and 22.54 |

Of the 0.39 us a turn, 0.29 is the hand-over and 0.11 the rest. With the old hand-over the changed kernel's turn would be 22.96, worked out, not run: a gain of 3 us, not 11.

Point by point, by the prediction's steps:

- *The old loop falls, the new one runs over PE to the scores and DVE from the maxima*: right. PE's piece was 0.08 longer than forecast, DVE's 0.04 shorter; the residual starts at 357.35, which is the forecast's 361.76 counted from the attended values, and the logits end at 358.28, forecast 362.68, the same to 0.01.
- *Hand-overs 0.35 and 0.04*: this is the step that failed in size. The second of the loop's two, from the scores to the first maximum, was 0.17: before, DVE did not stand for the scores (0.21 lay between them), and I took for it the 0.04 of the residual. The first was 0.06. I carried it over as a property of the two engines, where the "issue" in [rows 3] pointed to PE's own instructions. The four differences are 22.77 − 0.29 + 0.13 + 0.08 − 0.04 = 22.65.
- *More, 22.67 a turn and 1382.4 us, at 0.10*: this number was met, to 0.1 us, and by luck: its reason, a start-up of PE gone in a second place, wasn't.
- *Second hidden chunk 0.31 earlier, and 0.10 of a start-up*: right; with the projection back both are lost again (13.21 against 12.79).
- *Ranked costs nothing in DVE's hole*: right. *The hold*: it came, in most turns, and cost nothing in the changed kernel. The multiplication takes 0.83 and ends with POOL's sum (351.95 against 351.87), but then the single addition of the gates, 0.79 in [rows 4], takes 0.15; one held step replaced the other, and DVE was at the residual when the projection was (357.32 against 357.35). By the rule cited for that rival (the Trainium skill, "SBUF — State Buffer", section "SBUF: two separate sides") the trace agrees: started 0.53 behind POOL's sum, the step ended 0.08 behind it. What the rival had wrong for this kernel was the arrival, 0.37 late. The mechanism itself was right: where POOL's sum meets DVE later it costs 0.35 in every second turn (POOL's sum behind the first power) and 0.19 in each (ACT's row scales back).
- *ACT's copy of the row scales, at nothing*: right as long as it is moved; left where it was it costs 0.19 a turn, through POOL and the hold.
- *POOL closes the turn, 22.87*: not here, but close behind. In the changed kernel POOL waits for another engine by 0.13 us a turn; once the search is ahead of the maxima, POOL does close it, at 22.40, and with ACT's row scales back, at 22.86. My 22.82 for its own work was a sum with its holds in it.
- *Slower, from L = 0.31*: L was 0. Where another run makes the residual late, the scores follow with nearly all of it (0.32 of 0.35), as the rival's sum has it (L − 0.02). The mechanism exists; the changed kernel has some 0.1 us of room ahead of it.
- *Filling and tail at nothing*: the first two intervals sum to 39.58, before 39.48. From the last copy to the end of the span the changed kernel takes 670.1 us, before 672.2. So the intervals and the tail say 13 us where the medians differ by 11.2. With the new banks alone, where every order is the old one, the tail takes 671.2, so at most about half of its 2.2 us is the change's. The profiled execution without its slow turn is at 1380.7, the median at 1382.5. The long turn's surplus was anything from 0.4 to 5.9 us in the 14 traces, and the other executions have no trace, so these 1.8 us stay unplaced.

Why neither half does anything alone: before, two chains are nearly equally long. One is PE through projection, logits and second hidden chunk to the scores, the other DVE from the first scaling with search and ranked steps to the copy. The projection alone shortens the first, and the second stays (23.08). The later ranks and search shorten the second; on the first they take the rank sums off PE and put the search behind the maxima, and this chain stays at 23.07 only because the hand-over in it is 0.29 shorter too. With the old hand-over it would be 23.36, worked out, not run. Only both together show.

## What to carry to other kernels

When two chains close a loop together, try the parts of a change in pairs before calling one useless, and cut the loop at several points: a stretch that stays constant over the variants (8.40 here in 13 of 14 kernels, all with the same PE work ahead of the hidden layer) tells what these reorderings do not reach. Look where an inserted delay really arrives before reading its price: 0.27 us put in moved its place by 0.07. Where a row's idle time is put down to the engine's own issue, look at the queue ahead of it: a register computed between waits, or a satisfied wait standing behind the one that ends last, goes with 0.2 to 0.3 us in every turn here. Whether it can be mended without moving any work was not run. A step that must lie somewhere belongs where its engine stands anyway, here between the last scaling and the maxima and not behind them (4 us).

## What was unexpected in the hardware's behaviour

- Three instructions of PE's sequencer behind a released wait took 0.32 us before the first weight load, a hand-over of 0.35; with the last two of them behind it the hand-over was 0.24, and with a matmul that carries the wait itself 0.05.
- A held step is not lost time by itself: 0.83 us instead of 0.22 on DVE moved no end of a turn, and 1.18 instead of 0.83 cost 0.19. Freed of the hold in one step, DVE was held in another, a cast of 8 elements (1.24 us for 0.16). One small POOL step, 0.27 us from its start to the next, was worth 0.19 where POOL was the bound.
- In every profiled execution the 19th interval, somewhere from 408 to 448 us, is longer. In ten of the 14 it has a granted clock of 1.00 and 0.4 to 1.6 us too much; in the other four the clock is lower there and the surplus larger (0.88 and 4.4 us before, 0.82 and 5.9 after, 0.93 and 2.4, 0.82 and 5.7).
